# Softmax on two sequences at a time, and the values of four in one go

**Profile.** How to read it: one execution, slowest core, us unless ns; L and a number is a source line. 1 busy time by engine, 2 the same in 40 slices (tenths; PEclk the granted TensorE clock), 3 DMA queues, 4 the chain that set the end, 5 groups by cost and what they waited for, 6 DMA issues and landing times.

```text
span 334.7 us, 6984 instructions
## 1 busy us (share of the span) xinstructions
PE 305.4 (91%) x2124; PEld 272.2 (81%) x2124; DVE 235.5 (70%) x688; ACT 144.2 (43%) x407; POOL 164.6 (49%) x204
## 2 busy tenths in 40 slices
PE   0699699989999999999999999999999986987994
PEld 0566588878899899989998998898989885875994
DVE  2448769667578776877677867876788578785454
ACT  4128623555444535363437353625362634343010
POOL 1006957668744574556554664466356644642000
PEclk9999799999999999999999999999999999998799
DMA  7892011012102131302130212031101110110001
GB/s 265 288 382 54 10 41 65 5 47 49 66 5 77 21 90 39 79 7 74 63 79 4 77 63 72 8 79 64 47 2 48 65 14 33 41 64 34 0 33 63
DMA packets 34712, 21.91 MB, mean 65 GB/s; under 512 B 22658, under 2 KB 28930, under 8 KB 34306
## 3 DMA queue, kind: packets, MB, share of 16 engines
q1 hardware_dynamic: 32722, 15.07, 16.4%
q10 hardware_dynamic: 1968, 6.57, 5.3%
HBM read 16.39 MB, written 5.24 MB: 65 GB/s over the span
## 4 chain that ended last, share of the span: by engine, by line
PE 82%; DVE 7%; ACT 3%; POOL 3%; issue 2%; SPq 1%; DMA 1%; DVEq 0%; ACTq 0%
PE b_out L839 32%; PE b_qkv L839 22%; PE b_s L839 6%; PE b_o L908 5%; PE b_mix L847 4%; PE b_pt L895 4%; PE b_qkv L872 2%; PE b_out L965 2%; PE b_out L963 2%; PE b_out L976 2%; ACT Kbd_hi L434 1%; POOL att L324 1%; DMA wbd<-wcond_dram 1%; DVE w2b_lo L568 1%; DVE att L611 1%
## 5 line engine op out<-in xcount | busy, mean ns | idle before, releaser
L324 POOL TENSOR_TENSOR att<-att,rowmax 128x256 f32<-128x256 f32 x64 | 39.4, 616 | 43.6 <-DVE rowmax L614 43.3
L329 POOL TENSOR_TENSOR att<-att,rowinv 128x256 f32<-128x256 f32 x64 | 39.5, 617 | 37.5 <-DVE rowinv L620 37.4
L839 PE MATMUL b_out<-fw_hi,wfull_hi 128*128 128x324 f32 x224 | 56.7, 326 | 0.0
L447 ACT ACTIVATE att<-att 128x256 f32<-128x256 f32 x64 | 27.1, 423 | 66.0 <-POOL att L324 65.9
L839 PE MATMUL b_qkv<-wqkv_hi,hT_hi 128*128 128x512 f32 (+1 forms) x128 | 46.4, 362 | 1.4 <-DVE hT_lo L568 1.4
L342 POOL TENSOR_TENSOR Kbd_lo<-kT_lo,const 128x512 fp32r<-128x512 f32 x32 | 33.7, 1055 | 26.3 <-DVE kT_lo L568 26.3
L611 DVE TENSOR_TENSOR att<-b_s,const 128x256 f32<-128x256 f32 x64 | 26.8, 418 | 27.6 <-PE b_s L839 27.5
L839 PE MATMUL b_qkv<-wqkv_lo,hT_hi 128*128 128x512 f32 (+1 forms) x128 | 44.0, 344 | 0.0
L839 PE MATMUL b_qkv<-wqkv_hi,hT_lo 128*128 128x512 f32 (+1 forms) x128 | 43.8, 343 | 0.0
L839 PEld LDWEIGHTS b_out<-fw_hi,wfull_hi 128*128 128x128 f32 x224 | 39.5, 193 | 1.9 <-issue 1.2
L443 ACT COPY wo_raw<-b_pt 128x256 f32<-128x256 f32 x64 | 24.5, 382 | 31.0 <-PE b_pt L895 30.3
(11 more groups left out here) (144 smaller groups left out, 752.1 us busy)
## 6 DMA issues: line engine op xcount, KB each, us to landing
xt<-x_dram SPq DMA_DIRECT2D x16, 256.0 KB, 2.7
wfull<-xT_dram SPq DMA_DIRECT2D x8, 512.0 KB, 3.3
out_dram<-afbf_sb SPq DMA_DIRECT2D x16, 256.0 KB, 2.1
wqkv_raw<-wqkv_dram ACTq DMA_DIRECT2D x4, 384.0 KB, 5.2
wqkv_raw<-w2b_dram ACTq DMA_DIRECT2D x1, 1280.0 KB, 9.1
wbd<-wcond_dram SPq DMA_DIRECT2D x64, 4.0 KB, 1.5
afbf_sb<-afbf_dram ACTq DMA_DIRECT2D x1, 1024.0 KB, 4.8
wfull<-wf_dram ACTq DMA_DIRECT2D x1, 1024.0 KB, 5.5
```

Of the source, the lines that this page charges most:

```text
L324: nc.gpsimd.tensor_tensor(att[:, s % 4], att[:, s % 4], m, ALU.subtract).then_inc(sm["shifted"], 1)
L329: nc.gpsimd.tensor_tensor(att[:, s % 4], att[:, s % 4], r, ALU.mult).then_inc(sm["normed"], 1)
L447: nc.scalar.activation(att[:, s % 4], att[:, s % 4], ACT.Exp, scale=float(HD) ** -0.5).then_inc(sm["expd"], 1)
L839: last = nc.tensor.matmul(dst, a, b, start=(first and c == 0 and n == 0), stop=(final and c == len(chunks) - 1 and n == 2))
```

**Timings so far.**

| what | before |
| --- | --- |
| time, median of 3 runs | 336.4 us (335.52 to 338.37) |
| the profiled execution's own time | 336.47 us |
| its span in the profile | 334.7 us |
| PE (TensorE matmuls) busy | 305.4 us, 91% |
| PEld (weight loads) busy | 272.2 us, 81% |
| DVE (VectorE) busy | 235.5 us, 70% |
| ACT (ScalarE) busy | 144.2 us, 43% |
| POOL (GpSimd) busy | 164.6 us, 49% |
| mean granted TensorE clock | 0.984 |
| share of PE in the chain that ended last | 82% |

**Task.**

```python
qr, kr = apply_rope(q, cos, sin), apply_rope(k, cos, sin)
...
scores = jnp.einsum('bhqd,bhkd->bhqk', qr, kr) / np.sqrt(HD).astype(np.float32) + mask
attn = jax.nn.softmax(scores, axis=-1)
out = jnp.einsum('bhqk,bhkd->bhqd', attn, v)
out = out.transpose(0, 2, 1, 3).reshape(B, Sq, Dm)
return out @ Wo.T
```

**Change tried.** Scores, mask, maximum, shift, exponential, row sum, normalisation and transposition now work on two sequences (a duo) with one instruction of 512 columns where there were two of 256, or with the matmuls of both behind each other; they stand in every second slot. `att` holds two duos where it held four sequences. The values of a tile's four sequences are computed together, in slot 5 for the first tile and in slot 1 of the next pass for the second. On GpSimd in slot 7, the normalisation now stands ahead of the rotary sum.

```diff
-            def normalise(i, s):
-                pool.wait_ge(sm["inverted"], 8 * i + s + 1)
-                r = rowinv[:, s % 2, :].unsqueeze(2).broadcast_to([P, HKV, S])
-                nc.gpsimd.tensor_tensor(att[:, s % 4], att[:, s % 4], r, ALU.mult).then_inc(sm["normed"], 1)
+            def normalise(i, u):
+                pool.wait_ge(sm["inverted"], DUOS * i + u + 1)
+                r = rowinv[:, u % 2, :].unsqueeze(2).broadcast_to([P, DUO * HKV, S])
+                nc.gpsimd.tensor_tensor(att[:, u % 2], att[:, u % 2], r, ALU.mult).then_inc(sm["normed"], 1)
...
-                    if s == 0 and pair(k - 1):
-                        normalise(i - 1, SLOTS - 1)
-                    if s == 6 and pair(k):
-                        normalise(i, s - 1)
+                    if s == 7 and pair(k):
+                        normalise(i, s // DUO)
                     if s == 7 and k >= 0 and pair(k + 1):
                         rope_sum(i + 1, 1)
-                    if pair(k):
-                        shift(i, s)
-                    if s not in (0, 6) and pair(k):
-                        normalise(i, s - 1)
+                    if s % DUO == 0 and pair(k):
+                        shift(i, s // DUO)
+                    if s in (1, 3, 5) and pair(k):
+                        normalise(i, s // DUO)
...
-            def mask_and_max(i, k, s):
-                dve.wait_ge(sm["scored"], 8 * i + s + 1)
...
+            def mask_and_max(i, u):
+                dve.wait_ge(sm["scored"], DUOS * i + u + 1)
+                m = mask.unsqueeze(1).broadcast_to([P, DUO * HKV, S])
+                nc.vector.tensor_tensor(att[:, u % 2], b_s[:, :].rearrange("p (g k) -> p g k", k=S), m,
                                         ALU.add).then_inc(sm["masked"], 1)
...
                     if s == 7 and pair(k + 1):
                         rope_products(i + 1, k + 1, 1)
-                    if s == 0 and pair(k - 1):
-                        row_sums(i - 1, SLOTS - 1)
...
-                    if s == 6 and pair(k):
-                        row_sums(i, s - 1)
-                    if pair(k):
-                        mask_and_max(i, k, s)
+                    if s % DUO == 0 and pair(k):
+                        mask_and_max(i, s // DUO)
...
-                    if s not in (0, 6) and pair(k):
-                        row_sums(i, s - 1)
+                    if s % DUO == 1 and pair(k):
+                        row_sums(i, s // DUO)
...
+            def values(i, k, t):
+
+                pe.wait_ge(sm["pT_sb"], DUOS * i + 2 * t + 2)
+                pe.wait_ge(v_in[t], 64 * (i + 1))
+                if k > 0 or t > 0:
+                    pe.wait_ge(sm["oT_l"], 2 * i + t)
+                for b in range(SEQ_PER_TILE):
+                    for h in range(2):
+                        last = nc.tensor.matmul(b_o[64 * h:64 * h + 64, P * b:P * b + P], Vbd[:, t, b, h, :],
+                                                PTs[:, SEQ_PER_TILE * t + b, h, :], start=True, stop=True)
+                    last.then_inc(sm["pv"], 1)
...
-                    if pair(k) and s != 1:
-                        scores(i, k, s)
+                    if pair(k) and s % DUO == 0:
+                        scores(i, k, s // DUO)
...
-                    if late:
-                        probs_T(*before)
+                    if s == 1 and pair(k - 1):
+                        probs_T(i - 1, k - 1, DUOS - 1)
+                    if s in (3, 5, 7) and pair(k):
+                        probs_T(i, k, s // DUO - 1)
...
-                        if pair(k):
-                            scores(i, k, s)
-                        if late:
-                            values_batch(*before)
                         if a_next:
                             project_kv(i + 1, k + 1, 0)
+                        if pair(k - 1):
+                            values(i - 1, k - 1, 1)
...
+                        if pair(k):
+                            values(i, k, 0)
                         if a_next:
                             project_kv(i + 1, k + 1, 1)
...
-                        if pair(k):
-                            values_batch(i, k, SLOTS - 4)
...
-                        if pair(k):
-                            values_batch(*before)
...
-                    if late and s not in (0, 1, 6, 7):
-                        values_batch(*before)
```

**After the run.** The changed kernel takes 356.98 us (median of 4 runs, 356.59 to 358.81), against 337.28 us for the kernel before in the same comparison: 1.06 times as long, with a 95% interval of 1.0535 to 1.0665. The forecast was 348 us with a range of 335 to 356 us, so the direction was right and the loss was larger than the range allowed.

The account below looks back on a forecast made before the run. The prediction took TensorE to bound the kernel: 2.6 us lost less 0.8 us gained is 1.8 us a pair, over six to seven pairs about 12 us more, giving 348 us, range 335 to 356 us.

Parts of the forecast that it names:

- TensorE bounds the loop, and its work does not change: In the eight passes over pairs of tiles, TensorE issues matmuls almost without a break; matmuls, transposes and columns stay the same.
- A stop of about 1.6 us for the second tile's rotary sum: Before the second tile's transposes, TensorE waits about 1.6 us because GpSimd does the doubled normalisation ahead of the rotary sum.
- A second stop of about 0.7 us for the gate's low part: Before the expert matmuls, the gate's low part queues behind a mask and maximum twice as long: 0.7 us more.
- About 0.3 us on the first tile's rotary path: The first tile's rotary path may lose 0.3 us by queueing in the same way.
- A gain of 0.8 us a pair from stops and changes between short groups: On TensorE, doubling the softmax removes short stops and some changes between short groups, an estimated 0.8 us a pair.
- Six to seven pairs, and nothing else: Six to seven pairs run with the net loss of 1.8 us each, so about 12 us in all.

**Why the direction was right and the size was not.**

The main cause of the loss is one place in one queue. On GpSimd the change puts the normalisation of the last two sequences ahead of the rotary sum of the next pair, and that normalisation needs a row sum which VectorE takes only after the rotary products. TensorE, which is the bound, waited seven times and 13.0 us in all for that sum. With the two steps swapped back and nothing else altered the kernel took 343.4 us in place of 357.0 us; against the kernel before beside each, the loss fell from 19.7 to 7.4 us, by 12.3 us. The kernel before, given only that order, went from 336.0 to 346.9 us.

Point by point:

- *TensorE bounds the loop, and its work does not change.* Right. Its busy time moved from 305.4 to 306.9 us, while its share of the span fell from 91% to 87%.
- *A stop of about 1.6 us for the second tile's rotary sum.* Right: 1.61 us in the loop. The parts were 0.68 us (row sum), 0.25 us (reciprocal) and 1.05 us (normalisation), against 0.7, 0.2 and 1.1 us forecast. Two small errors cancel in the total: the rotary sum began 1.9 us later behind its products than before, not 2.1 us, and TensorE reached its transposes about 0.6 us earlier, not 0.4 us. In the first pass the stop was 3.0 us.
- *A second stop of about 0.7 us for the gate's low part.* Right in size: 0.70 us. But taking it away is not worth its length. With the gate's part moved ahead, besides the swap, TensorE waited 0.68 us for the finished output instead and the time went from 343.4 to only 342.7 us, inside the intervals.
- *About 0.3 us on the first tile's rotary path.* Not seen: no loop pass of the kernel after waits there.
- *A gain of 0.8 us a pair from stops and changes between short groups.* This step failed by size: the gain was about 0.2 us. A pass of the loop lost 2.12 us (36.82 − 34.70) and not 1.8 us, while its two stops add up to 1.61 + 0.70 = 2.31 us. When all the loop's waits but two of 0.2 us had been moved away, the period was 34.47 us against 34.70 us before. The stops counted as a gain were not in the loop: the 2.2 us of waits for probabilities in the stretch that was read are two waits of the last pass, at 283 and 287 us. Nor did the doubled softmax shorten the rest: with the values taken for two sequences at a time again, and no wait left in the loop, the period was 34.68 us.
- *Six to seven pairs, and nothing else.* This step failed too, and by more. All seven passes lost, 17.1 us, or 2.4 us each, more than the loop's 2.12 us. Outside those came 0.8 us at the start, which stand there before any softmax and are not shown to come from the change, and 2.0 us in the last pass, where no term of the sum stood. In the last pass a copy of probabilities waits on ScalarE behind an exponential at the end of a doubled chain (a stop of 2.5 us), and the choice of experts waits on VectorE behind a doubled row sum (TensorE then stops for 2.4 us). Putting the first and last passes in order gave 3.2 us in a kernel with the earlier waits moved away (340.6 to 337.5 us). It took TensorE's waits for such copies from 4.5 to 0.6 us, but with the choice of experts ahead of the row sum TensorE still stopped for 2.6 us there; what else holds that step was not found.

So 2.12 × 7 = 14.8 us, 2.3 us more in the first two and the last of these seven passes, 2.0 us in the eighth and 0.8 us at the start make 19.9 us of span; the forecast had 12.

The clock adds to the first passes. In the first one TensorE stopped for 3.04 us, and the same group of mixing matmuls took 1.05 us before that stop and 1.91 us after it, as the timeline of the changed kernel shows:

```profile
67.61 1.05 PE L839 MATMUL b_mix<-wbd,xt 128*128 128x128 f32 x8
...
74.90 0.65 PE L864 MATMUL b_qkv<-const,qk 128*128 128x128 f32 x4 [3.04 <-POOL qk L334]
...
76.40 1.91 PE L839 MATMUL b_mix<-wbd,xt 128*128 128x128 f32 x8
```

The granted clock of 75 to 80 us was 0.66 after, a mean of its two levels of 2.4 and 1.2 GHz, and 1.00 before and with the two steps swapped back. That is at most 0.34 × 5 = 1.7 us of lost matmul time, a part of the 2.3 us above. The stops of 1.61 us in the loop left the clock at 1.00.

That a step can be held by a place in a queue at all is what the Trainium skill states in "PSUM — Partial Sum Buffer", section "Engine vs sequencer instructions": the queues of ScalarE, VectorE and GpSimd are strictly first in, first out. The trace agrees: the operands of the rotary sum were ready near 182.4 us, GpSimd stood idle until 183.34 us, and the sum began only at 184.35 us, behind the normalisation. On the saving per instruction that the change makes, the Trainium skill states in "VectorE: DVE Perf Modes", section "The TRN2 errata — SBUF-src ops pay a fixed extra latency per instruction", that one large tile pays a fixed latency once. The trace agrees here too, with 683 ns for a doubled row sum against 2 × 410 ns.

**What to carry to other kernels.**

When one engine bounds the kernel, fewer and longer instructions on the others bring it little, and each longer step can make late whatever stands behind it in its queue: for every step that the bound engine waits for, add up what comes ahead of it, and how much slack it had. A wait that is taken away is worth only the slack of the next step, so follow the period and not the wait (here 36.82 us, then 35.02, 34.79, 34.88 and at last 34.47 us as one wait after another was moved away). Count the first and the last pass by themselves: they have less work beside the chain, and a stop there can also cost clock (0.66 for 5 us here).

**What the runs showed of the hardware.**

On each engine a step of 512 elements costs well under two of 256: 1.05 against 2 × 0.62 us for GpSimd's operation on two tensors, 0.68 against 2 × 0.41 us for VectorE's row sum, and 0.63 against 2 × 0.42 us for ScalarE's exponential. What a doubled step saves, 0.14 to 0.21 us, came off engines that were not the bound.

The granted clock stayed at 1.00 through the loop of the changed kernel, with stops of 1.61 and 0.70 us in each pass, and fell after the stop of 3.04 us. But the length of a stop does not settle it. Near 36 us TensorE stops for 3.80 us in the kernel before and in the same kernel with the order on GpSimd altered. The mixing matmuls behind that stop took 1.91 us in the first and 1.05 us in the second; the granted clock of 35 to 40 us was 0.70 and 1.00:

```profile
36.43 0.66 PE L872 MATMUL b_qkv<-const,qk 128*128 128x128 f32 x4 [3.80 <-DVE qk L596]
37.74 1.91 PE L847 MATMUL b_mix<-wbd,xt 128*128 128x128 f32 x8
```

```profile
37.30 0.66 PE L874 MATMUL b_qkv<-const,qk 128*128 128x128 f32 x4 [3.80 <-DVE qk L598]
38.28 1.05 PE L849 MATMUL b_mix<-wbd,xt 128*128 128x128 f32 x8
```
